# Late part of a graph-network and expert kernel: order of the last results, the last logits and the unsorted quad

### What does this kernel compute?

```python
x = x + gnn(layernorm(x), adj, ...)      # conv1, 17-tap conv2, distance attention, GRU gates
x = x + ffn(layernorm(x), router_w, router_b, W1, b1, W2, b2)

def ffn(x, ...):                          # 32 experts, hidden size 32
    xf = x.reshape(-1, D)
    idx = argmax(xf @ router_w.T + router_b, axis=-1)
    h = relu(einsum('nd,ndh->nh', xf, W1[idx]) + b1[idx])
    return relu(einsum('nh,nhd->nd', h, W2[idx]) + b2[idx]).reshape(x.shape)
```

### What does the change do?

The late part is put in another order on all engines. On VectorE the results of `late(0)` are taken ahead of the last quad's logits and its row statistics follow the list; the first listed group is prepared right after `late(2)`; `choose(last_quad)` comes after the second; `dense_setup` is cut into four parts, one for each of the listed groups 1 to 4 (counted from 0). On TensorE what `step` did for the last quad behind the loop stands now in the late part, with the results of `late(0)` ahead of the logits (`score`). The dense pieces begin at the listed group 5 (`DENSE_SLOT`) instead of ahead of the listed groups, on TensorE and ScalarE. The end rows are sent by SP for 18 experts, not 20, and by ScalarE for 14 in portions of 3, 3, 4 and 4, the first of them within the step of quad 31.

```diff
@@ -53,7 +53,8 @@
 MASK = -(2.0 ** 100)
 BLOCKS = 8
 BLOCK_EXPERTS = EXPERTS // BLOCKS
-SP_ENDS = 20
+SP_ENDS, SOME_ENDS = 18, (3, 3, 4, 4)
+DENSE_SLOT = 5
 
 BANKS = (5, 6, 9, 4, 2, 3, 0, 1, 7, 8)
...
@@ -739,6 +740,16 @@
                     last = act.activation(t_hid[0:HID, p, cols], source[0:HID, cols], ACT.Relu,
                                           bias=t_w1[0:HID, p, t, HID:HID + 1])
                 last.then_inc(t_hid_ok, 1)
+
+            act_ends = [act.alloc_register(f"act_end{i}") for i in range(max(SOME_ENDS))]
+
+            def some_ends(k):
+
+                if k == 0:
+                    act.wait_ge(last_known, 1)
+                    act.sem_inc(act_passed, 1)
+                first = SP_ENDS + sum(SOME_ENDS[0:k])
+                end_experts(act, act_ends[0:SOME_ENDS[k]], range(first, first + SOME_ENDS[k]))
 
...
@@ -816,6 +827,8 @@
                     wait_quad(act, gru_e, q + (-1))
                     act.activation(work[:, TZ, :], bank[5], ACT.Tanh, bias=vec[:, V_HZ:V_HZ + 1],
                                    scale=0.5).then_inc(tz_ok, 1)
+                if q.n == QUADS - 1 and q.it is None:
+                    some_ends(0)
...
@@ -868,23 +872,23 @@
 
             turn_rows(late(0), turn_bank[late(0).par])
             turn_rows(late(1), turn_bank[late(1).par])
+            some_ends(1)
             hidden(late(0), hid_bank[late(0).par])
-            some_ends(0)
+            some_ends(2)
             turn_rows(late(2), turn_bank[late(2).par])
             hidden(late(1), hid_bank[late(1).par])
-            some_ends(1)
+            some_ends(3)
+            hidden(late(2), hid_bank[late(2).par])
             act.activation(d_w1.rearrange("p (e h) -> p e h", e=EXPERTS), w1b1[:, :, 0:HID], ACT.Copy).then_inc(d_w1_ok, 1)
-            hidden(late(2), hid_bank[late(2).par])
-            some_ends(2)
-            dense_normalize()
-            dense_piece(0)
-            dense_piece(1)
             for m in range(EARLY, LATE + 1):
                 if m < LATE:
                     turn_rows(late(m), turn_bank[late(m).par])
                 if m > EARLY:
                     hidden(late(m - 1), hid_bank[late(m - 1).par])
-                dense_piece(m - EARLY + 2)
+                if m - EARLY == DENSE_SLOT - 1:
+                    dense_normalize()
+                if m - EARLY >= DENSE_SLOT:
+                    dense_piece(m - EARLY - DENSE_SLOT)
 
         @block.vector
...
@@ -1106,30 +1110,34 @@
                                          in1=rows[:, :, R_X:R_X + D], op0=ALU.max, op1=ALU.add
                                          ).then_inc(t_out_ok, 1)
-                    for rest, part in ((b1_parts[rows, :], b1_masked[rows, 0, :]), (b2_parts[rows, :], b2_bf[rows, :])):
+                if part == 0:
+                    dve.wait_ge(parts_loaded, 16 * 2 * PARTS)
+                    link(dve.tensor_copy(ident_bf[:], ident[:]))
+                    link(dve.memset(no_weights[:], 0.0))
+                    link(dve.memset(other[:], 0.0))
+                    link(dve.tensor_tensor(own[:], ident[0:top, 0:EXPERTS], ident[0:top, EXPERTS:2 * EXPERTS], ALU.add))
+                    link(dve.tensor_tensor(own[:], own[:], ident[0:top, 2 * EXPERTS:top], ALU.add))
+                    link(dve.tensor_scalar(other[0:EXPERTS, :], own[0:EXPERTS, :], -1.0, -MASK, ALU.add, ALU.mult))
+                if part in (1, 2):
+                    whole_b, kept = ((b1_parts[:], b1_masked[:, 0, :]), (b2_parts[:], b2_bf[:]))[part - 1]
+                    for k in range(PARTS):
+                        rows = slice(k * EXPERTS, (k + 1) * EXPERTS)
                         for j in range(k):
-                            link(dve.tensor_copy(part, rest))
...
+                    link(dve.tensor_tensor(b1_masked[:], own[:].rearrange("p (e o) -> p e o", o=1).to_broadcast(shape),
+                                           b1_parts[:].rearrange("p (o h) -> p o h", o=1).to_broadcast(shape), ALU.mult))
+                    link(dve.tensor_tensor(b1_masked[:], b1_masked[:],
+                                           other[:].rearrange("p (e o) -> p e o", o=1).to_broadcast(shape), ALU.add))
+                    dve.sem_inc(d_ready, 1)
 
...
@@ -1307,22 +1315,24 @@
 
             close(last_quad)
             prepare(late(2), True)
-            row_stats(last_quad)
+            results(late(0), out_bank[late(0).par], True)
             sum_logits(last_quad)
             list_tiles(LISTED, True)
-            results(late(0), out_bank[late(0).par], True)
+            row_stats(last_quad)
+            results(late(1), out_bank[late(1).par], True)
             keep_list(2, bank[1], EARLY, LISTED)
-            results(late(1), out_bank[late(1).par], True)
-            choose(last_quad)
             results(late(2), out_bank[late(2).par], True)
-            dense_setup()
             prepare(late(EARLY), True)
             for m in range(EARLY, LATE + 2):
                 if m + 1 < LATE:
                     prepare(late(m + 1), True)
                 if m >= EARLY + 2:
                     results(late(m - 2), out_bank[late(m - 2).par], True)
-                if m - EARLY + 2 == BLOCKS + 1:
+                if m == EARLY:
+                    choose(last_quad)
+                if 1 <= m - EARLY < DENSE_SLOT:
+                    dense_setup(m - EARLY - 1)
+                if m - EARLY == DENSE_SLOT + BLOCKS + 3:
                     dve.wait_ge(d_done, 1)
                     dve.scalar_tensor_tensor(out=x_nat[:, dense_quad.par, :, :], in0=by_graph(bank[3]), scalar=0.0,
...
@@ -1458,6 +1468,20 @@
                                      stop=g == QG - 1)
                 last.then_inc(counted, 1)
 
+            def turn_close(q):
+
+                wait_quad(pe, gru_f, q)
+                turn(bank[3], lambda g: work[:, F_, g * 128:g * 128 + 128]).then_inc(gruT_done, 1)
+
+            def score(q):
+
+                wait_quad(pe, places_ok, q + (-1))
+                wait_quad(pe, lg_sum, q + (-1))
+                for g in range(QG):
+                    last = pe.matmul(bank[1][:, g * EXPERTS:(g + 1) * EXPERTS],
+                                     work[:, F_, g * 128:g * 128 + 128], wrout, start=True, stop=True)
+                last.then_inc(logit_done, 1)
+
             def turn_list(k, dst):
 
...
@@ -1467,13 +1491,7 @@
                 front, back = q + 1, q + (-1)
                 n = pick_at(q, 2)
                 if q.n == QUADS:
-                    wait_quad(pe, nmp_lo_ok, last_quad)
-                    turn_rows(late(0), turn_bank[late(0).par])
-                    wait_quad(pe, shared_ok, last_quad)
-                    turn_rows(late(1), turn_bank[late(1).par])
-                    wait_quad(pe, tr_ok, last_quad)
-                    wait_quad(pe, tz_ok, last_quad)
-                    hidden(late(0), hid_bank[late(0).par])
+                    return
                 if q.n == FIRST_PICK + 2 and q.it is None:
...
@@ -1495,16 +1513,9 @@
                     last.then_inc(nmp_done, 1)
                 if back.exists():
 
-                    wait_quad(pe, gru_f, back)
-                    if q.exists():
-                        wait_quad(pe, routed_ok, q)
-                    turn(bank[3], lambda g: work[:, F_, g * 128:g * 128 + 128]).then_inc(gruT_done, 1)
-                    wait_quad(pe, places_ok, back + (-1))
-                    wait_quad(pe, lg_sum, back + (-1))
-                    for g in range(QG):
-                        last = pe.matmul(bank[1][:, g * EXPERTS:(g + 1) * EXPERTS],
-                                         work[:, F_, g * 128:g * 128 + 128], wrout, start=True, stop=True)
-                    last.then_inc(logit_done, 1)
+                    wait_quad(pe, routed_ok, q)
+                    turn_close(back)
+                    score(back)
                 if q.exists():
                     conv2(q, range(12, 15))
...
@@ -1641,18 +1652,25 @@
                 elif step == BLOCKS + 1:
                     dense_results(BLOCKS - 1).then_inc(d_done, 1)
 
-            turn_rows(late(2), turn_bank[late(2).par])
-            hidden(late(1), hid_bank[late(1).par])
+            wait_quad(pe, nmp_lo_ok, last_quad)
+            turn_rows(late(0), turn_bank[late(0).par])
+            wait_quad(pe, shared_ok, last_quad)
+            turn_rows(late(1), turn_bank[late(1).par])
+            wait_quad(pe, tr_ok, last_quad)
+            wait_quad(pe, tz_ok, last_quad)
+            hidden(late(0), hid_bank[late(0).par])
+            turn_close(last_quad)
             wait_quad(pe, gh_ok, last_quad)
             wait_quad(pe, w_ok, last_quad)
             results(late(0), out_bank[late(0).par], True)
+            score(last_quad)
+            turn_rows(late(2), turn_bank[late(2).par])
+            hidden(late(1), hid_bank[late(1).par])
+            results(late(1), out_bank[late(1).par], True)
+            hidden(late(2), hid_bank[late(2).par])
             wait_quad(pe, lg_sum, last_quad)
```

(28 more changed lines are left out.)

### What does the profiler show before the change?

One profiled execution on the slowest core, in us unless ns is written; L12 is line 12 of the kernel. 1 busy time (PEld: TensorE's weight loads), 2 busy tenths in 40 slices (PEclk: granted clock), 3 DMA queues, 4 the chain that ended last, 5 costly groups with the idle time before them and its releaser, 6 DMA issues.

```text
span 993.1 us, 19992 instructions
## 1 busy us (share of the span) xinstructions
PE 906.8 (91%) x6067; PEld 791.3 (80%) x6067; DVE 689.8 (69%) x2245; ACT 465.5 (47%) x906; POOL 634.5 (64%) x706
## 2 busy tenths in 40 slices
PE   3899999999999999999999999999999999759880
PEld 3788888888888888888888888888888888537660
DVE  6366777777777887777777777777777778654430
ACT  3344444444444455555555555555555554324330
POOL 5545555555555557777777767777777775626774
PEclk9999999999999999999999999999999999569665
DMA  4104111111110111111111111111111112433310
GB/s 126 43 23 76 33 33 34 32 32 32 32 33 23 44 44 54 47 40 44 47 52 53 51 48 53 51 53 53 53 53 53 43 34 65 142 77 80 90 60 0
DMA packets 80444, 50.64 MB, mean 51 GB/s; under 512 B 15554, under 2 KB 76216, under 8 KB 80260
## 3 DMA queue, kind: packets, MB, share of 16 engines
q1 hardware_dynamic: 62002, 31.33, 11.8%
q0 software_dynamic: 9344, 16.69, 5.0%
q10 hardware_dynamic: 9042, 1.95, 1.2%
HBM read 30.92 MB, written 21.10 MB: 52 GB/s over the span
## 4 chain that ended last, share of the span: by engine, by line
PE 37%; POOL 22%; issue 18%; DVE 13%; ACT 7%; DMA 1%; ACTq 0%; POOLq 0%; DVEq 0%
PE psum L1373 9%; PE psum L1375 8%; PE psum L1374 8%; POOL out L620 5%; PE psum L1383 4%; DVE work L1285 4%; POOL sorted_rows L601 4%; POOL h_lo L660 3%; POOL work L665 3%; PE psum L1402 2%; PE psum L1413 2%; POOL xn L536 2%; POOL rstd L533 2%; PE psum L1505 2%; POOL att L672 2%
## 5 line engine op out<-in xcount | busy, mean ns | idle before, releaser
L1373 PE MATMUL psum<-h_hi,wt_hi 128*128 128x256 f32 x832 | 249.1, 299 | 0.0
L1375 PE MATMUL psum<-h_hi,wt_lo 128*128 128x256 f32 x832 | 238.4, 287 | 0.0
L1374 PE MATMUL psum<-h_lo,wt_hi 128*128 128x256 f32 x832 | 238.1, 286 | 0.0
L620 POOL DMA_INDIRECT out<-t_out,ids x156 | 158.6, 1016 | 77.0 <-issue 51.9
L1373 PEld LDWEIGHTS psum<-h_hi,wt_hi 128*128 128x128 f32 x832 | 158.0, 190 | 6.1 <-issue 3.8
L1375 PEld LDWEIGHTS psum<-h_hi,wt_lo 128*128 128x128 f32 x832 | 157.8, 190 | 0.0
L1374 PEld LDWEIGHTS psum<-h_lo,wt_hi 128*128 128x128 f32 x832 | 157.6, 189 | 0.0
L601 POOL DMA_INDIRECT sorted_rows<-row,slot x124 | 124.6, 1005 | 38.9 <-issue 35.3
L655 POOL TENSOR_TENSOR h_lo<-h,h_hi 128x256 fp32r<-128x256 f32 x32 | 23.5, 734 | 149.8 <-ACT h_hi L808 149.8
L1373 PE MATMUL psum<-xnT_hi,wt_hi 128*128 128x512 f32 (+1 forms) x160 | 68.2, 426 | 5.2 <-POOL xnT_lo L647 2.8
L770 ACT ACTIVATE xnT<-psum 128x512 f32<-128x512 f32 x32 | 19.2, 599 | 107.7 <-PE psum L1383 107.7
(11 more groups left out here) (237 smaller groups left out, 2298.0 us busy)
## 6 DMA issues: line engine op xcount, KB each, us to landing
rows_in<-sorted_rows SPq DMA_DIRECT2D x156, 66.0 KB, 1.9
x_nat<-in_x SPq DMA_DIRECT2D x32, 256.0 KB, 3.3
adj_nat<-in_adj SPq DMA_DIRECT2D x32, 256.0 KB, 2.9
out<-t_out,ids POOLq DMA_INDIRECT x156
sorted_rows<-row,slot POOLq DMA_INDIRECT x124
sorted_rows<-fill_row SPq DMA_DIRECT2D x20, 66.0 KB
work<-in_L_gnn_conv_w SPq DMA_DIRECT2D x1, 1088.0 KB
sorted_rows<-fill_row ACTq DMA_DIRECT2D x13, 66.0 KB, 1.6
```

Of the source, the lines that this page charges most:

```text
L620: pool.indirect_dma_start(out=out_rows[:, :], out_offset=bass.IndirectOffsetOnAxis(ap=ids[:, n.par, t:t + 1].bitcast(u32), axis=0), in_=t_ ...
L1373: pe.matmul(dst, wh, hi, start=start, stop=False)
L1374: pe.matmul(dst, wh, lo, start=False, stop=False)
L1375: return pe.matmul(dst, wl, hi, start=False, stop=stop)
```

### How long did it take before?

| | us |
|---|---|
| time, median of 3 runs (lowest, highest) | 994.27 (993.59, 997.07) |
| profiled execution: its time, its span | 994.87, 993.1 |
| PE busy in the span | 906.8 (91%) |
| VectorE, ScalarE, GpSimd busy | 689.8 (69%), 465.5 (47%), 634.5 (64%) |
| GpSimd busy in 900 to 970 us | 52.6 of 70 |
| PE busy in 900 to 970 us | 59.0 of 70 |

### What was predicted before the run?

GpSimd's 68 row scatters were taken to bound the last 120 us, so the end moves with the first listed result. First scatter was put 10.5 us earlier; 994.3 - 10.3 = 984.0 us, range 979.5 to 990.0.

### Faster or slower?

Faster: a run takes 0.83% less time than it did.

| | before | changed |
|---|---|---|
| time, median (lowest, highest), us | 994.11 (993.59, 997.07), 4 runs | 987.13 (985.65, 988.62), 4 runs |
| profiled execution: time, span, us | 994.87, 993.1 | 987.89, 986.1 |

The ratio is 0.9917 with a 95% interval of 0.9902 to 0.9933, so the kernel got faster by about 0.8%; between the two medians lie 7.0 us (0.7%).

The account below looks back on a forecast made before the run.

Parts of the forecast that it names:

- GpSimd's 68 scatters of the listed groups set the end: Last 120 us: GpSimd, never starved after its first scatter, steps 1.29 us; the end moves by what the first result moves.
- Preparation of the first listed group about 7.5 us earlier: VectorE, ahead of the first listed group: rows landed and normalized at 871.5 to 872 instead of 879.24.
- the term for the fetch: Fetch of the listed groups' rows: at about 865.5 us, list turned later but end rows written earlier.
- ScalarE's four portions at no cost on the path: End rows sent by ScalarE in four portions: claimed to cost ScalarE nothing on the path.
- 13 us from preparation to the first results: First listed group to `t_out`: 13 us against 15, without dense pieces, with choice and one set-up part, clock at half.
- The dense work fits under the scatters: Listed groups 5 to 14: a group with dense work takes 4.3 us at full clock, under GpSimd's 5.17 us.
- the 4.3 us worked out from counts: TensorE, group with dense work: about 31 matmuls, at full clock 36 pass in 5 us.
- The other course that the prediction named: Clock stays at half through ten dense groups, 2 us each over GpSimd's pace, 20 us or more: 1003 us; slower 0.07.
- the 885.5 of the forecast: GpSimd's first scatter of a listed group at about 885.5 us, 10.5 us earlier.
- the 6 to 6.5 that the forecast allowed: From fetch at about 865.5 us to rows landed and normalized at 871.5 to 872.

Follow-up runs that it names:

- the unsorted quad's move alone: Kernel before with set-up in four parts among the listed groups, dense pieces from listed group 5, first listed group prepared right behind `late(2)`, old order otherwise: 983.75 us.

### Why was the prediction right, and what it missed?

**The main cause.** The 17 listed groups come last, and GpSimd sends their results out by 68 row scatters, four for each group. The last quad isn't sorted and has work of its own: a set-up of masks on VectorE and dense pieces on TensorE and ScalarE. The time went down because VectorE's set-up and the first dense pieces for this unsorted quad no longer stand between the fetched rows and the first results that GpSimd scatters. With that work put back ahead and the rest of the change kept, the kernel took 994.35 us, ratio to the old kernel 1.0004 (0.9995 to 1.0014): no gain is left. With the set-up and the dense pieces alone moved in the old kernel, and everything else in the old order, it took 983.75 us, 10.6 us less than the old kernel. So the new order of results, logits and list brought none of the gain.

**GpSimd's 68 scatters of the listed groups set the end.** Right. From the first to the last start they took 86.7 us before and 86.9 us after, and 86.2 to 87.6 us in all eight kernels. The last one started 7.0 us earlier, as did the end of the span. This is the search that the Trainium skill describes in "Perfetto Trace Analysis", section "Optimization Strategy": find the gaps on the limiting engine in its stretch and what ends them. The case agrees: the gap of 18.61 us fell to 10.98. The same page, section "DMA Instruction — SWDGE (GPSIMD)", says that such an instruction's profiled end is the end of its descriptor generation, not of the data's way. The trace agrees: 0.97 us is shown for a scatter, and VectorE's wait for a group's landed scatters ended at 967.67 us, 1.2 us after the end that the profile shows for the last of them (965.50 + 0.97).

**Preparation of the first listed group about 7.5 us earlier.** It came 5.9 us earlier, at 873.31 instead of 879.24 us. That the preparation would no longer wait for the set-up was right, the term for the fetch was not: the rows were to be fetched at about 865.5 us and were at 869.47. This is the step that missed: the list was taken to come a little later and the end rows earlier, with ScalarE's four portions at no cost on the path. Two delays were missed. ScalarE sends a portion of three end rows ahead of evicting the hidden values of `late(0)`; its queue was issuing up to 852.3 us, and TensorE's results, logits and list stood behind. With this portion sent behind the hidden values the kernel took 984.30 us instead of 987.13, and the values came 1.2 to 2.4 us earlier. And the list, ready at 862.08, was turned only at 867.21, as TensorE had the results of `late(1)` and the products of `late(2)` in front of it. With the turn ahead of them it took 983.95 us. The old order had neither: its list was turned 0.3 us after its values were ready. With both undone the kernel took 982.38 us, 4.8 us less than 987.13 and not the 6.0 us of the two gains together, though with executions from 980.37 to 985.44 us this isn't settled.

**13 us from preparation to the first results.** It took 13.9 us (873.31 to 887.25), as VectorE also waited 2.1 us for the next group's rows. In the old kernel it was 15.2 us (to 894.47), with dense pieces between. What VectorE's set-up was worth by itself: put back alone, with the dense pieces left late, it made the kernel 2.9 us slower (990.01 us), and its first scatter 4.3 us later; the dense pieces on TensorE and ScalarE, with the choice of experts, make up the rest up to 994.35.

**The dense work fits under the scatters.** Right. The granted clock was 0.50, the level of 1.2 GHz, in the plain groups from 885 to 900 us, and 1.00, the level of 2.4 GHz, from 905 to 940 us, when each group carried dense work. A group with it then took 4.7 us (the first product of one dense block starts at 911.25, of the next at 915.94), more than the 4.3 us worked out from counts but under GpSimd's 5.17. The other course that the prediction named, a clock that stays at half and costs 20 us, didn't come true. That the clock rises with this work agrees with the Trainium skill, "TensorE: Matmul & The Clock Gate", section "What's actually happening", by which activity releases a throttle that is the default. But the dense work isn't all that raises it: with the set-up and the dense pieces alone moved in the old kernel, plain groups already had 1.00 in 880 to 885 us.

**Size.** 984.0 us were forecast and 987.13 measured. In the profiled execution the first scatter came at 888.81 us, 3.3 us behind the 885.5 of the forecast, and this adds up from three terms. The fetch was 4.0 us late, of which 1.0 us is that the 32 quads ended later than in the execution before (844.13 against 843.11). But the preparation followed it after 3.8 us and not after the 6 to 6.5 that the forecast allowed, so it was only 1.3 to 1.8 us late. The stretch to the results was 0.9 us longer than forecast, and the one from there to the scatter took 1.6 us where the forecast had left 0.5 to 1.0. So a late fetch was partly made up by an allowance for landing rows that was too large, which was luck. The sum itself took off 10.3 us where the forecast first scatter lay 10.5 us earlier; nothing hangs on these 0.2 us.

### What carries over to other kernels?

Where one engine works off a fixed queue at a fixed pace to the end, look for what comes before its first item, and move everything else into the stretch that it bounds, as long as each item's share stays under that pace. When work on the path is taken away, the next releaser shows: while the set-up hid it, a fetch 2.2 us later cost nothing (994.35 against 994.3 us); with the set-up gone, taking 2.5 and 4.1 us out of its way gave 2.8 and 3.2 us. Issuing DMAs is work too: three of them, with the load of their registers, ahead of one eviction cost 1.2 to 2.4 us on the path, though no engine is shown busy.

### What did the runs show of the hardware?

- The granted clock stayed at 0.50 through 885 to 900 us of the changed kernel although matmuls are shown for 15.00 of 15.00 us. The same plain groups had 1.00 in 880 to 885 us of the kernel with the unsorted quad's move alone, where matmuls are shown for 2.75 of 5.00 us. In these rows the busy share didn't tell the level. The half clock cost little here, as GpSimd was the slower one.
- Loading nine or ten expert ends into SP's registers took 0.8 to 2.9 us, three or four on ScalarE 0.31 to 1.0 us. These times are in none of the busy shares.
- The span ends 9.4 us after the last scatter's instruction, before (983.66 to 993.1) and after (976.69 to 986.1) alike. What fills this tail wasn't looked into.
